# A chunked linear-attention kernel: v and the turned sums share a PSUM bank, k gets its own, the start is reordered

**Profiler page.** The page is one execution under the profiler, slowest core; times in us unless marked ns, Lnnn a source line. Parts: engine busy times, 40 slices in busy tenths (PEclk is TensorE's granted clock), DMA queues, the critical chain, the costliest instruction groups (busy, mean ns, idle before and its releaser), DMA issues.

```text
span 297.0 us, 13635 instructions
## 1 busy us (share of the span) xinstructions
PE 263.5 (89%) x5750; PEld 207.6 (70%) x5750; DVE 186.2 (63%) x839; ACT 145.1 (49%) x419; POOL 168.6 (57%) x326
## 2 busy tenths in 40 slices
PE   0788899999999999999999999999999999999630
PEld 0443678877877887877788787778877787787520
DVE  2263374767766766776767678676767767766331
ACT  3115335555556555555646555554565555555210
POOL 6030331577557657755765766577567657753563
PEclk9999799999999999999999999999999999999955
DMA  5700010121121122122212221221231122101111
GB/s 184 193 0 7 23 55 22 39 83 50 44 75 55 52 62 83 40 62 69 67 47 55 83 58 41 68 70 37 63 84 55 51 64 82 43 24 49 30 29 26
DMA packets 26305, 17.26 MB, mean 58 GB/s; under 512 B 3458, under 2 KB 25602, under 8 KB 26244
## 3 DMA queue, kind: packets, MB, share of 16 engines
q1 hardware_dynamic: 26244, 16.38, 19.4%
HBM read 6.47 MB, written 4.72 MB: 38 GB/s over the span
## 4 chain that ended last, share of the span: by engine, by line
PE 53%; DVE 24%; ACT 11%; POOL 6%; issue 3%; DMA 1%; POOLq 0%; SPq 0%; ACTq 0%; DVEq 0%
ACT sq L594 7%; PE bankS L336 6%; PE bankN L390 5%; PE bankT L427 5%; PE bankST L411 5%; PE bankX L462 5%; PE bankX L466 4%; PE bankT L438 4%; PE bankN L374 4%; PE bankV L454 4%; DVE stat L653 4%; DVE on L755 3%; POOL h L811 3%; DVE tt L762 3%; POOL rr L809 3%
## 5 line engine op out<-in xcount | busy, mean ns | idle before, releaser
L559 ACT ACTIVATE A<-bankS 128x512 f32<-128x512 f32 x72 | 43.0, 598 | 52.2 <-PE bankS L341 52.2
L390 PEld LDWEIGHTS bankN<-vp,A 64*64 64x64 f32 x2304 | 50.0, 134 | 3.0 <-issue 1.2
L390 PE MATMUL bankN<-vp,A 64*64 64x17 f32 x2304 | 52.0, 205 | 0.0
L336 PE MATMUL bankS<-qbd,k 64*64 64x256 f32 x576 | 51.9, 396 | 0.0
L411 PE MATMUL bankST<-vp,ktok 64*64 64x68 f32 x512 | 42.9, 234 | 0.0
L799 POOL TENSOR_TENSOR rn<-ve,minus_half 128x3 f32<-128x3 f32 x24 | 21.0, 876 | 37.3 <-DVE ve L661 37.3
L786 POOL TENSOR_TENSOR rn<-ve,minus_half 128x3 f32<-128x3 f32 x24 | 20.7, 862 | 34.0 <-DVE ve L661 34.0
L811 POOL TENSOR_TENSOR h<-h,tt 128x384 f32<-128x384 f32 x24 | 24.1, 1005 | 23.5 <-DVE tt L762 23.5
L653 DVE BATCH_NORM_STATS2 stat<-h 128x6 f32<-128x128 f32 x144 | 31.2, 272 | 6.3 <-POOL h L811 6.3
L411 PEld LDWEIGHTS bankST<-vp,ktok 64*64 64x64 f32 x512 | 30.6, 133 | 6.0 <-issue 2.7
L804 POOL TENSOR_SCALAR xn<-h,rn 128x128 f32<-128x128 f32 x72 | 31.8, 455 | 2.5
(11 more groups left out here) (120 smaller groups left out, 533.4 us busy)
## 6 DMA issues: line engine op xcount, KB each, us to landing
qbd<-q SPq DMA_DIRECT2D x96, 48.0 KB, 1.9
result<-y SPq DMA_DIRECT2D x48, 96.0 KB, 2.4
h<-in_txt SPq DMA_DIRECT2D x32, 96.0 KB, 2.6
h<-in_txt SPq DMA_DIRECT2D x16, 64.0 KB, 2.6
pix<-in_patches SPq DMA_DIRECT2D x1, 512.0 KB, 6.1
h<-himg SPq DMA_DIRECT2D x7, 64.0 KB, 1.9
pix<-in_patches SPq DMA_DIRECT2D x1, 384.0 KB, 4.8
wts<-in_weights SPq DMA_DIRECT2D x1, 324.0 KB, 4.5
```

The lines of the kernel that those rows point to most:

```text
L336: pe.matmul(sc_ps[C * half:C * half + C, hh, :], k[r][ch, x0:x0 + C], qbd[r][ch, :, x0:x0 + C], start=True, stop=False, skip_group_check=True)
L390: mm = pe.matmul(nd_ps[C * hh:C * hh + C, half, c0:c0 + W1E], A[j][tok, hh, h4, :], vp[r][tok, j, HB * hh + h4, :], start=False, stop=(h4 ...
L559: act.activation(A[j][:, :, :, :].rearrange("p b h l -> p b (h l)"), sc_ps, ACT.Relu).then_inc(s_A, 1)
```

**Timings so far.**

| what | before |
|---|---|
| time, median of 3 runs | 298.48 us (298.4 to 298.83) |
| profiled execution: time / span | 298.77 us / 297.0 us |
| PE busy | 263.5 us (89%) |
| DVE busy | 186.2 us (63%) |
| ACT busy | 145.1 us (49%) |
| POOL busy | 168.6 us (57%) |
| chain that ended last | PE 53%, DVE 24%, ACT 11%, POOL 6% |

**Reference program.**

```
h = concat([tokenize(x), txt], axis=1)                # 16 sequences of 64 + 512 tokens, 128 wide
n = layernorm(h)
q, k, v = split(n @ qkv_w.T + qkv_b)                  # 8 heads of 16
q = (elu(q) + 1) / 4;  k = elu(k) + 1
log_l = log(0.9 + 0.1 * sigmoid(n @ decay_w.T + decay_b))
cum = clip(cumsum(log_l, axis=1), -50, 50)
kd, qd = k * exp(-cum), q * exp(cum)
num = qd @ cumsum(kd (x) v);  den = qd . cumsum(kd) + 1e-6
o = (num / den) @ out_w.T + out_b
h = h + o * rsqrt(mean(o * o) + 1e-8) * norm_scale
h = h + layernorm(h)                                  # what the last block comes to in this kernel
```

**Patch.** k has a bank of its own (bankK); v, the running decays, the turned sums and the projection share bankV. TensorE makes q, k and v one after the other, ScalarE copies v out of the bank, the turn comes in two halves, and the turn of k stands ahead of the projection. In one half of a tile the two head halves' output rows are swapped (`rows_of`). In the start, the row spread and column sums come first on TensorE, the noisy weights are made layer by layer, all image gates run before the steps with one table load behind them, and VectorE makes the first third of group 0's q blocks, which a transfer made before.

```diff
-        oT_ps = bankT[:, 0:GT]
+        oT_ps = bankV[:, 0:GT]
 (o_ps alike)
+            def rows_of(half, hh):
+                x = hh if half == 0 else 1 - hh
+                return slice(C * x, C * x + C)
...
 def inter
-  mm = pe.matmul(nd_ps[ch, half, SB * j:SB * j + SB], q[r][ch, x0:x0 + C], S[j][ch, half, :],
-                 start=False, stop=False, skip_group_check=True)
+  mm = pe.matmul(nd_ps[rows_of(half, hh), half, SB * j:SB * j + SB], q[r][ch, x0:x0 + C],
+                 S[j][ch, half, :], start=False, stop=False, skip_group_check=True)
...
+            def turn(g, half):
+                if half == 0:
+                    pe.wait_ge(s_on, 2 * g + 2)
+                    if g > 0:
+                        pe.wait_ge(s_t, g)
+                    if g + 2 < N_GROUPS:
+                        pe.wait_ge(s_vc, g + 3)
                 else:
+                    pe.wait_ge(s_turned, g + 1)
                 for j in range(TILES):
+                    for hh in (0, 1):
+                        x0 = P * j + C * half
+                        rw = rows_of(half, hh)
+                        mm = pe.matmul(oT_ps[C * hh:C * hh + C, x0:x0 + C], on[g % GROUPS][rw, half, j, :],
+                                       cst_of["ident"][rw, rw], start=True, stop=True, skip_group_check=True)
+                mm.then_inc(s_oTps if half else s_turned, 1)
...
 def project
                 pe.wait_ge(s_oT, g + 1)
+                if g + 2 < N_GROUPS:
+                    pe.wait_ge(s_clip, g + 3)
...
 def make_v
                 if g > 0:
-                    pe.wait_ge(s_vp, g)
+                    pe.wait_ge(s_clip, g)
+                if g > 2:
+                    pe.wait_ge(s_t, g - 2)
...
 def make_k
-                pe.wait_ge(s_q, g + 1)
+                if g > 0:
+                    pe.wait_ge(s_kt, g)
...
 def cumulate
                 pe.wait_ge(s_before, 3 * g + 3)
+                if g < 2:
+                    pe.wait_ge(s_vc, g + 1)
+                else:
+                    pe.wait_ge(s_oT, g - 1)
...
 TensorE, one step
                 if new:
                     make_q(n)
+                    make_k(n)
                     make_v(n)
...
                     scores(c, 2)
+                if old:
+                    turn(m, 0)
+                if cur:
                     add_state(c, 1, 1)
                     intra(c, 1)
                 if old:
-                    turn(m)
-                if new:
-                    make_k(n)
+                    turn(m, 1)
+                if new:
                     cumulate(n)
...
                     inter(c, 2)
+                if new:
+                    turn_k(n)
                 if old:
                     project(m)
-                if new:
-                    turn_k(n)
...
 ScalarE, one step: the exponential of k moves up behind that of q, the copy of k turned moves ahead of the squares
                     act.activation(ez[r][:, :, :], v_ps[:, :, D:VD], ACT.Exp, scale=-1.0).then_inc(s_ez, 1)
+                    act.activation(vs[r][:, :, :], v_ps[:, :, 0:D], ACT.Copy).then_inc(s_vc, 1)
...
 VectorE, one step: k moves up behind q, ahead of the decays
-                    dve.tensor_tensor(vp[r][:, :, :, 0:E], v_ps[:, :, 0:D].rearrange("p t (h e) -> p t h e", h=H),
+                    dve.tensor_tensor(vp[r][:, :, :, 0:E], vs[r][:, :, :].rearrange("p t (h e) -> p t h e", h=H),
...
 TensorE, the start
+            pe.wait_ge(s_const, 1)
+            pe.wait_ge(rows_sem, 16)
+            pe.matmul(bankK[:, 0:3 * D], all_ones[0:2, :], rows[:, 0:3 * D], start=True, stop=True).then_inc(s_rows, 1)
+            pe.matmul(sum_ps, all_ones[0:2, :], rows[:, 3 * D:], start=True, stop=False)
+            pe.wait_ge(wts_sem, 16)
+            pe.matmul(sum_ps, minus_ones[:, :], wts[:, 0:QKVD], start=False, stop=True).then_inc(s_colsum, 1)
             pe.wait_ge(s_noise, 1)
             image_gate(0)
```

More of the change, by code:

```diff
@@ L39 @@
 _at = 0
-for _n, _w in (("U", C), ("ident", P), ("neg", C), ("blocks", SB), ("pos", P)):
+for _n, _w in (("U", C), ("ident", P), ("neg", C), ("blocks", SB), ("own", HB), ("pos", P)):
     CST[_n] = (_at, _w)
@@ L127, in build @@
         cc = ring("cc", [P, TILES, H])
+        vs = ring("vs", [P, TILES, D])
         vp = ring("vp", [P, TILES, H, W1E])
@@ L148, in build @@
         bankX = ps("bankX", [P, 512])
-        bankT = ps("bankT", [P, 512])
+        bankK = ps("bankK", [P, 512])
         bankV = ps("bankV", [P, 512])
@@ L153, in build @@
         bankN = ps("bankN", [P, 2, 512])
-        xqk_ps = bankX[:, 0:GT]
+        xq_ps = bankX[:, 0:GT]
+        k_ps = bankK[:, 0:GT]
         v_ps = bankV[:, 0:TILES * VD].rearrange("p (t n) -> p t n", t=TILES)
@@ L160, in build @@
         st_ps = bankST[:, 0:2 * SB].rearrange("p (b n) -> p b n", b=2)
-        oT_ps = bankT[:, 0:GT]
-        o_ps = bankT[:, 0:GT].rearrange("p (t n) -> p t n", t=TILES)
+        oT_ps = bankV[:, 0:GT]
+        o_ps = bankV[:, 0:GT].rearrange("p (t n) -> p t n", t=TILES)
         sum_ps = bankST[:, 0:QKVD]
[L164 to L167, removed]
+        row_ps = {n: bankK[:, a:a + w] for n, (a, w) in ROW.items()}
+        gate_ps = [bankS[:, 0, :], bankN[:, 0, :], bankS[:, 0, :]]
+        inner_ps = [bankS[:, 1, :], bankN[:, 1, :], bankS[:, 1, :]]
+        himg_ps = [bankV, bankST, bankV]
         cst_sem, wts_sem, n_sem, rows_sem, cols_sem = (
@@ L195, in build @@
                              "oT_product", "oT_copied", "o_product", "o_read"))
-        s_open, s_inter, s_first = sem("sums_opened"), sem("earlier_chunks_added"), sem("first_half_added")
+        s_open, s_inter, s_turned = sem("sums_opened"), sem("earlier_chunks_added"), sem("first_half_turned")
+        s_first = sem("first_half_added")
+        s_vc, s_qfirst = sem("v_copied"), sem("first_q_blocks")
         s_ms, s_rr, s_t, s_h2, s_st2, s_rn2, s_y = (
@@ L223, in _ @@
             sp.dma_start(eo[:], eo_in[0:1, :].broadcast_to([P, 2 * D])).then_inc(cols_sem, 16)
+            sp.dma_start(rows[:], rows_in).then_inc(rows_sem, 16)
             sp.dma_start(w12[:], noisy_w).then_inc(n_sem, 16)
@@ L227, in _ @@
             sp.dma_start(wts[:], wts_in).then_inc(wts_sem, 16)
-            sp.dma_start(rows[:], rows_in).then_inc(rows_sem, 16)
             sp.dma_start(cst[:], cst_in).then_inc(cst_sem, 16)
@@ L266, in _ @@
                         sp.wait_ge(s_zero, 1)
+                    x0 = P if n == 0 else 0
                     for h4 in range(HB):
-                        sp.dma_start(qbd[n % GROUPS][h4::HB, h4, :],
-                                     q[n % GROUPS][h4::HB, :]).then_inc(s_qbd[n % GROUPS], 16)
+                        sp.dma_start(qbd[n % GROUPS][h4::HB, h4, x0:],
+                                     q[n % GROUPS][h4::HB, x0:]).then_inc(s_qbd[n % GROUPS], 16)
                 if 0 <= m - 1:
@@ L304, in image_h @@
                 mm.then_inc(s_hps, 1)
+            pe.wait_ge(s_const, 1)
[4 more added lines that the diff above has]
+            pe.matmul(sum_ps, minus_ones[:, :], wts[:, 0:QKVD], start=False, stop=True).then_inc(s_colsum, 1)
             pe.wait_ge(s_noise, 1)
             image_gate(0)
+            pe.wait_ge(s_noise, 2)
             image_inner(0)
[L309 to L314, removed]
             image_h(0)
             image_gate(1)
+            image_gate(2)
             image_inner(1)
-            pe.wait_ge(s_parts, 2)
-            image_gate(2)
             pe.wait_ge(cst_sem, 16)
@@ L326, in scores @@
                     pe.wait_ge(s_small, 1)
+                    pe.wait_ge(s_qfirst, 1)
+                    pe.wait_ge(s_u, 3)
                 if j == 0:
                     pe.wait_ge(s_k, g + 1)
+                if T == 1 or (j == 0 and T > 0):
                     pe.wait_ge(s_qbd[r], 16 * HB * (g // GROUPS + 1))
@@ L350, in open_sums @@
                     pe.wait_ge(s_on, 2 * g)
-                else:
-                    pe.wait_ge(s_u, 3)
                 for half in (0, 1):
@@ L356, in open_sums @@
                     for hh in (0, 1):
-                        mm = pe.matmul(den[C * hh:C * hh + C, :, :, E], eps_i[tok, tok],
+                        mm = pe.matmul(den[rows_of(half, hh), :, :, E], eps_i[tok, tok],
                                        vp[r][tok, :, HB * hh:HB * hh + HB, E], start=True, stop=False,
@@ L389, in intra @@
                         for hh in (0, 1):
-                            mm = pe.matmul(nd_ps[C * hh:C * hh + C, half, c0:c0 + W1E], A[j][tok, hh, h4, :],
+                            mm = pe.matmul(nd_ps[rows_of(half, hh), half, c0:c0 + W1E], A[j][tok, hh, h4, :],
                                            vp[r][tok, j, HB * hh + h4, :], start=False, stop=(h4 == HB - 1),
@@ L414, in add_state @@
                 mm.then_inc(s_st if half else s_first, 1)
[L416 to L419, removed]
+            def turn(g, half):
[5 more added lines that the diff above has]
+                        pe.wait_ge(s_vc, g + 3)
                 else:
```

(80 more changed lines are left out.)

**After the run.** Change in run time: +3.8%.

The changed kernel takes 308.29 us (median of 4 runs, 307.43 to 310.69) against 298.65 us for the kernel before on the same chip (298.4 to 300.39): a ratio of 1.0375 (95% interval 1.0315 to 1.0434), 9.6 us slower. The profiled execution took 308.16 us, its span 306.4 us against 297.0.

The account below looks back on a forecast made before the run. TensorE was taken to set the pace in the 24 steps of about 10.3 us; 298.5 + 9 for the steps - 4.5 at the start gave about 303 us, range 292 to 310.

Parts of the forecast that it names:

- The start: Before the steps: column sums and row spread move into idle TensorE time, with an earlier table load; gains 4 to 5 us.
- the wait behind the squares: VectorE's division queues behind ScalarE's squares (0.90 us), with less TensorE work to cover them: about 0.15 us more a step.
- the wait before `cumulate`: TensorE stands still before cumulate for ScalarE's copy of the turned sums (0.49 us): 0.6 us every step with handoffs.
- the saving: TensorE time taken out of each step by the quadrants and the split turn: together about 0.35 us.
- the net plus 0.4 us a step: Added waits less removed matmul time in each of 24 steps: plus 0.4 us, about plus 9 us in all.
- the shared bank: cumulate, directly behind the turn's second half, now waits for ScalarE's copy of the turned sums: 0.6 us every step.
- VectorE's k: VectorE makes k (0.56 us) before the decays, so running sums come later; largely beside the wait for ScalarE's copy.
- The earlier-chunk matmuls: Four matmuls of a tile use four different array quadrants instead of two twice: 0.1 us less than 0.24 us each tile.
- The turn: Stands at 0.74 us; each half still uses only two quadrants, so about 0.1 us less was expected.
- a separate bank for k: Buys little in a step, since TensorE was not waiting for that bank; no size given.

**Why the prediction was right in kind and short in size.**

**The main cause.** TensorE set the pace before, and the change put two waits into its order that are not covered. Ahead of `cumulate`, the matmuls of the running decays, its idle time grew from 0.04 to 0.71 us a step; ahead of `open_sums`, the first matmuls of a group's attention sums, from 0.16 to 0.49 us. That is 1.0 us, less about 0.4 us of matmul time saved: 0.6 us a step, 13.2 us in 22 steps. The start gave 4.5 us back, the end took 0.65. Taking away what makes `cumulate` wait (the running decays in another bank, v made ahead of k on TensorE, and k behind the running sums on VectorE) brought the time from 308.29 to 297.81 us; the projection ahead of the turn of k, as it stood before the change, brought it from there to 290.77 us. These edits together are worth 17.5 us. What is left of the change then beats the kernel before, timed beside it at 298.1 us, by 7.3 us, though TensorE still idles 0.37 us a step ahead of `cumulate`.

**What had covered the wait.** In the kernel before, TensorE made k between the turn and `cumulate`. In the step at 154 us the turn ends at 154.11, the copy of the turned sums at 154.63 and the running sums at 154.60 us; k's matmuls run to 154.97. Over 20 steps the weight loads of `cumulate` (PEld) waited 12.3 us for the running sums, 0.6 us each, while the matmuls went on:

```profile
154.11 0.86 PE bankX L466 x2
```

```profile
154.23 0.37 DVE L734 TENSOR_TENSOR before<-before,L 128x8 f32<-128x8 f32 x2
```

```profile
PEld bankV L473 <- DVE before L734: 12.3, 20, 0.8
```

So the change uncovered this wait by making k elsewhere. No run puts k back between the turn and `cumulate` with the rest as changed; how much of the loss that alone would undo is not shown.

**The step that failed: the size of the wait behind the squares.** It was said that with the turn of k moved ahead of the projection, less TensorE work covers ScalarE's squares (0.90 us), for about plus 0.15 us a step; the 0.15 was given without a working. The wait was rightly foreseen, but it measured plus 0.33. The 0.18 us a step by which it was short make 4 us in 22 steps, of the 5.3 us by which the time came out above the forecast. The path from the start of the squares over the mean square, a state copy, the reciprocal and the division to `open_sums` takes 2.24 us before (146.14 to 148.38 us) and after (148.19 to 150.43 us), and the 0.48 us of turning k no longer stand beside it. The end of this path in the kernel before:

```profile
148.38 0.30 PE bankN L357 x8
```

With the waits ahead of `cumulate` lessened, the projection put back ahead of the turn of k took 7.0 us off the time, 0.31 us a step.

The other terms of a step were nearer: the wait before `cumulate` was put at 0.6 and grew by 0.67, the saving at 0.35 and came to 0.40. So the net plus 0.4 us a step should have been plus 0.6. The forecast had plus 9 us for the steps against 13.2 measured, and with the same 4.5 us off at the start it came to 303 us against 308.29.

**Right: the direction, and the shared bank.** It was said that `cumulate`, right behind the second half of the turn, must wait for ScalarE's copy of the turned sums, 0.6 us with handoffs. With the order of v and k put back on all engines and the bank still shared, the trace has 0.69 us of idle for that copy in every step, and 304.35 us. The running decays lie in other columns than the turned sums. The Trainium skill, page "PSUM — Partial Sum Buffer", section "PSUM bank collisions raise a hardware error", states that two engines must not touch one bank and quadrant at a time even at different addresses; that is a reason for the wait that the program makes. No run here shows a collision, only what the wait costs.

**Right: VectorE's k lies beside the same wait.** With VectorE's k put back behind the running sums alone, nothing moved (309.07 us). With the running decays in another bank alone, nothing moved (307.87 us). In the step read from the changed kernel, the two waits end 0.06 us apart, so either holds TensorE without the other.

**Missed: a third path to the same wait.** TensorE now makes q, k and v one after the other, and the prediction named no cost of that order. But v carries the decay logits, and k in front of it delays them by 0.65 us. With the two other waits gone the time was 305.45 us, and only with v ahead of k as well did it fall to 297.81. In the changed kernel itself this path lies beside the other two; no run shows that it added to its time.

**The saving had other parts than said.** The earlier-chunk matmuls with their output rows swapped in one half take less TensorE time, as was said. The groups of the profile pages before and after, 512 records each:

```profile
L374 PE MATMUL bankN<-S,q 64*64 64x68 f32 x512 | 32.4, 230 | 0.0
```

```profile
L385 PE MATMUL bankN<-S,q 64*64 64x68 f32 x512 | 25.6, 236 | 0.0
```

That is 6.8 us over 64 tiles, 0.11 us each, where 0.1 was estimated. One matmul takes no less than before (236 ns against 230); more of them run at a time. The Trainium skill, page "TensorE: Matmul & The Clock Gate", section "Part 3: Packing small matmuls — row/col tiling", states that matmuls in different tiles of the array run concurrently; the trace agrees with these 6.8 us. The turn, for which 0.1 us was forecast, gained nothing: 0.74 us in the chain before, 0.22, 0.06, 0.06 and 0.42 us after. It was also said that a separate bank for k buys little. But k, made right behind q, takes 0.65 us in the chain where it took 0.86 behind the turn, another 0.2 us a step. These parts, three tiles of 0.11 and the 0.2, are estimates: the busy times of groups overlap, and together they make more than the 0.40 us by which TensorE's busy time fell.

**Right: the start.** Forecast were 4 to 5 us, from the column sums and the row spread moved into time in which TensorE idled, and from an earlier table load; `make_q` of step 0 starts 4.5 us earlier. Of the three matmul pieces, 4.20 us in the chain before, one of 1.68 us is left, and the first product of the image layers starts at 11.95 instead of 16.16 us. No run separates the table load and the other edits of the start.

**What to carry to other kernels.**

When an engine works its list in order and another engine's copy frees the bank for its next entry, put other work of a copy's length between the two, or give the entry a bank of its own. Where several waits end at the same instruction, the trace names only the last, and taking them away one by one can show nothing, as here: list every path to that instruction, with its end time, and take them away together. When work is moved ahead to free a buffer, look also at what it used to cover: here 0.48 us of turning k had hidden part of a path over ScalarE and VectorE, and 0.86 us of making k had hidden a wait for both.

**What the runs showed of the hardware.**

A float32 matmul of 384 columns leaves two records in these traces. For k in the changed kernel, right behind q (same shape), all 48 records take 0.486 us; so do all 48 in the kernels with v ahead, where k stands behind v (136 columns, also over the whole array). In the kernel before, behind the turn's 64x64 matmuls, the records of the same matmul take 0.486 to 0.590 us, median 0.524. The ends of matmuls are modelled, but the piece in the chain says the same: 0.65 us against 0.86. The records of the weight loads hardly differ (0.190 us behind q, 0.186 to 0.189 behind the turn), so a longer weight load is not the difference. What it is the runs do not tell.
